# A transformer block with routed experts: the routing plan made in two parts, all expert activations on ScalarE

## The diff under test

The routing groups become (0-5), (5-10), (10-15) and (15-25) tiles. A plan for tiles 0 to 14 alone (`plan_a`, 34 pieces) is made on VectorE between the pieces of the attention steps, eight pieces a step instead of five, and covers the first 8 slots, which hold full chunks only. The last group of ten tiles is routed, and the plan for all the rest made (`plan_b`, 33 pieces), within slots 1 to 5 by `fill`: 4, 8 and 2 pieces at three places of a slot. The first 8 slots of the program have slot numbers known when it is built. All eight activations of a slot are ScalarE's; the scaling of the expert biases moves from VectorE to GpSimd. Token rows of tiles 15 to 24 are stored once early, before they are final, and again when routed. The working buffers move.

```diff
+GROUPS = [(0, 5), (5, 10), (10, 15), (15, NT)]
+TA = 15
+CA = 8
+CB = SLOTS - CA
-ROUTE_STEP = [last_batch(U * g + U - 1) + 3 for g in range(NG)]
+ROUTE_STEP = [last_batch(t1 - 1) + 3 for t0, t1 in GROUPS[:-1]]
+PLAN_STEP = ROUTE_STEP[-1] + 3
...
 # SyncE
+                if b == 16:
+                    sp.dma_start(rows_by_tile[:, TA:NT, :], X[:, TA:NT, :]).then_inc(rest_stored, 16)
...
             for e in range(2, E):
+                if e == 4:
+                    sp.wait_ge(xsw_ready, 2)
+                    store_rows(NG - 1)
+                if e == 6:
+                    sp.wait_ge(tok_ready, 2)
                 load_w1(e)
                 load_w2(e)
...
 # GpSimd, in the first stage
+                if i in (B - 2, B - 1):
+                    gather_rows(0, i - B + 2)
...
 # TensorE
+            def count_experts(n, bk, t1):
+                pe.wait_ge(route_done, n + 3)
+                oh = OH[:, :, 0:t1]
+                mm(PS[:, bk, 0:E * t1], ones_b[:, :], oh, start=True, stop=True).then_inc(count_done, 1)
+                mm(PS[:, bk, 200:200 + E * t1], tri[:, :], oh, start=True, stop=True).then_inc(count_done, 1)
+            def invert_plan(bk, at0, t1, width):
+                pe.wait_ge(place_ready, t1 // U)
+                for t in range(t1):
+                    last = mm(PS[:, bk, at0:at0 + 2 * width], place[:, t, :], carry[:, t, 0:2 * width], start=(t == 0), stop=(t == t1 - 1))
+                last.then_inc(inv_done, 1)
             for i in range(STEPS1):
                 if i < B:
                     scores(i)
+                if i == B - 2:
+                    invert_plan(1, 400, TA, CA)
...
+                if i == PLAN_STEP - 1:
+                    pe.wait_ge(dve_w, 1)
+                    count_experts(0, 1, TA)
+                if i == B:
+                    turn_rows(0)
...
-            keep_busy(45)
...
             def step2(g, j):              # slot s = 2g+j; "before" is slot s-1
+                if before: h_products(s-1)
+                if isinstance(g, int) and 2 * g + j == 6:
+                    invert_plan(3, 0, NT, CB)
+                if now ...: turn_rows(now[0])
+                if before: y_products(s-1, e)
+                if isinstance(g, int) and 2 * g + j == 2:
+                    count_experts(1, 2, NT)
...
 # ScalarE, in a slot
-                    ge(act, h0_done, s + 1)
-                    for c in range(HC // 2):
-                        last = nc.scalar.activation(hT[:, c, :], PS[:, 0, c * P:(c + 1) * P], ACT.Relu, bias=b1s[:, r, c:c + 1])
-                    last.then_inc(hT0_ready, 1)
+                    for half, (done, ready) in enumerate(((h0_done, hT0_ready), (h1_done, hT1_ready))):
+                        ge(act, done, s + 1)
+                        for c in range(HC // 2):
+                            n = half * HC // 2 + c
+                            last = nc.scalar.activation(hT[:, n, :], PS[:, half, c * P:(c + 1) * P], ACT.Relu, bias=b1s[:, r, n:n + 1])
+                        last.then_inc(ready, 1)
+                if isinstance(g, int) and 2 * g + j == 1:
+                    act.wait_ge(route_seq, LINKS * (NG - 1) + 2)
+                    nc.scalar.activation(rt[:, 1, :], rt[:, 0, :], ACT.Exp).then_inc(rexp_done, 1)
...
 # VectorE, in the first stage (after g < NG - 2, which keeps five pieces a step)
+                    elif i >= start:
+                        first = 8 * (i - start) + (0, 2, 3, 5, 6)[slot]
+                        for piece in range(first, first + (2, 1, 2, 1, 2)[slot]):
+                            if piece <= LINKS:
+                                route(g, piece)
+                            elif piece - LINKS - 1 < PLAN_A:
+                                plan_a(piece - LINKS - 1)
+                if i == B - 2:
+                    tokens_a()
+                if i == B:
+                    first_slot()
...
 # VectorE, in a slot
+            def step2(g, j):
+                    e = take_rows(s, sg, r)
+                    ge_alone(dve, h0_done, s)
+                    ge_alone(dve, expert_ready, e + 1)
+                    copy_weights(s, e, 0)
+                fill(g, 4)
+                    ge_alone(dve, h1_done, s)
+                    copy_weights(s, e, 1)
+                fill(g, 8)
+                if isinstance(g, int) and 2 * g + j == 6:
+                    tokens_b()
+                if before:
                     ge(dve, y_done, s + 1)
                     v.scalar_tensor_tensor(ysb[:, r, :], PS[:, 4, 0:D], tg[:, 2:3], b2_bc[:, e, :], ALU.mult, ALU.add).then_inc(y_ready, 1)
+                fill(g, 2)
+            steps(dve, step2, 2, SLOTS, ends=2, head=7)
```

More of the change, by code:

```diff
@@ L29 @@
 U = 5
-NG = NT // U
+GROUPS = [(0, 5), (5, 10), (10, 15), (15, NT)]
+NG = len(GROUPS)
+GMAX = 10
+TA = 15
+CA = 8
+CB = SLOTS - CA
+FAR = 8192.0
 CTX = KC * SK + 3 * D
@@ L59 @@
 BACK_STEP = [None, 5, 14]
-ROUTE_STEP = [last_batch(U * g + U - 1) + 3 for g in range(NG)]
+ROUTE_STEP = [last_batch(t1 - 1) + 3 for t0, t1 in GROUPS[:-1]]
+GROUP_OF = {t: g for g, (t0, t1) in enumerate(GROUPS) for t in range(t0, t1)}
+PLAN_STEP = ROUTE_STEP[-1] + 3
 STEPS1 = B + 3
@@ L192, in flamingo_kernel @@
         M, NG8 = view(MN, 0, KC, D), view(MN, KC * D, KC, D + E)
[L194 to L206, removed]
+        PLAN = 6 * EW
+        cum, cex, acc, far = [view(W1A, PLAN + i * E * NT, E * NT) for i in range(4)]
+        le = view(W1A, PLAN + 4 * E * NT, SLOTS, E)
+        carry = view(W1A, PLAN + 1056, NT, 2 * SLOTS, dt=BF16)
+        place = view(W1A, PLAN + 1856, NT, P, dt=BF16)
+        xs_first = [view(W1A, 4 * EW + r * ROW, ROW) for r in range(2)]
+        xs_later = [view(WK, 4096, ROW), view(MN, 3 * D, ROW)]
+        w1s = [view(WK, 0, HID), view(WK, 1536, HID)]
+        xsT = view(WK, 1024, KC, P)
+        xsw = view(WK, 1280, D)
+        hT = view(WK, 2560, HC, P)
+        ysb = view(WK, 3584, 2, D)
+        b1s = view(WK, 4416, 2, HC)
+        gamma_bc, beta_bc, gb2_bc = [view(MN, i * D, D) for i in range(3)]
         ring3 = [W1A[:, r * CTX:(r + 1) * CTX] for r in range(RING3)]
@@ L299, in behind, with steps @@
             return unroll * g + r, g, r
-        def steps(eng, step, unroll, total, ends=1):
-            for g in range(ends):
+        def steps(eng, step, unroll, total, ends=1, head=None):
+            head = head or ends
+            for g in range(head):
                 for j in range(unroll):
                     step(g, j)
-            with eng.Fori(ends, total // unroll) as g:
+            with eng.Fori(head, total // unroll) as g:
                 for j in range(unroll):
@@ L310, in steps, with planned_first, rows_in @@
                     step(g, j)
+        def planned_first(s):
+            return isinstance(s, int) and s < CA
+        def rows_in(s, r):
+            return xs_first[r] if isinstance(s, int) and s < 2 else xs_later[r]
         def tile_at(step, lag):
@@ L482, in _, with gather_later @@
                         regroup(n)
[L484 to L496, removed]
+            def gather_later(g, j):
+                if not (isinstance(g, int) and g == 0):
+                    gather_rows(g, j)
+            steps(pool, gather_later, 2, SLOTS, head=5)
             for s in y_stored:
@@ L576, in _, with transposes @@
             last.then_inc(gate_t, 1)
+            def transposes(b_, src, n_rows, n):
+                for c in range(n):
+                    last = nc.tensor.transpose(PS[:, b_, c * n_rows:(c + 1) * n_rows],
+                                               src[0:n_rows, c * P:(c + 1) * P], ident[0:n_rows, 0:n_rows])
+                return last
             def scales_by_band():
@@ L691, in _ @@
-            last.then_inc(inv_done, 1)
-            pe.wait_ge(tok_ready, 1)
-            keep_busy(45)
[L694 to L700, removed]
-            def step2(g, j):
[L704 to L711, removed]
-                            for c in range(HC // 2):
[L713 to L742, removed]
-                        pe.sem_inc(y_done, 1)
@@ L744, in _, with h_products @@
-            steps(pe, step2, 2, SLOTS)
+            pe.wait_ge(tok_ready, 1)
+            pe.wait_ge(plan_seq, SEQ_A)
+            def h_products(s):
+                ge(pe, xsT_ready, s + 1)
+                for half, done in enumerate((h0_done, h1_done)):
+                    ge(pe, w1_ready, 2 * s + half + 1)
+                    for c in range(HC // 2):
+                        for k in range(KC):
+                            cols = slice((half * HC // 2 + c) * P, (half * HC // 2 + c + 1) * P)
+                            last = mm(PS[:, half, c * P:(c + 1) * P], w1s[k][:, cols], xsT[:, k, :], start=(k == 0), stop=(k == KC - 1))
+                    last.then_inc(done, 1)
@@ new lines, in y_products @@
+            def y_products(s, e):
+                ge(pe, y_ready, s)
+                for half, ready in enumerate((hT0_ready, hT1_ready)):
+                    ge(pe, ready, s + 1)
```

(208 more changed lines are left out.)

275 lines of the change are left out of this document (149 added, 126 removed).

## The computation

```python
# x: (32, 100, 256) = 3200 tokens, ctx: (32, 361, 256); all float32
x = x + tanh(g_xattn[0]) * cross_attention(layernorm(x), ctx, ctx, low-rank weights)   # softmax over 361 keys
x = x + tanh(g_ffn[0])   * experts(layernorm(x))
x = x + tanh(g_xattn[1]) * linear_attention(layernorm(x), ctx, ctx)
x = x + tanh(g_ffn[1])   * quantised_ffn(layernorm(x))

def experts(x):                       # 8 experts, 256 -> 1024 -> 256
    scores = softmax(x @ gate_w.T + gate_b)
    topk_scores, topk_idx = top_k(scores, 2)
    out = zeros
    for i in range(8):                # a later expert overwrites an earlier one
        wi = weight of expert i (0 if not among the two)
        h = relu((x * wi) @ w1[i].T + b1[i])
        out = where(wi > 0, h @ w2[i].T + b2[i], out)
    return out
```

## The kernel as it stood

| | before |
|---|---|
| median of 3 runs | 635.53 us (634.82 to 638.93) |
| profiled execution's own time, its span | 632.04 us, 630.3 us |
| TensorE matmul busy (share of span) | 563.0 us (89%) |
| VectorE busy | 387.7 us (62%) |
| ScalarE busy | 273.7 us (43%) |
| GpSimd busy | 192.6 us (31%) |
| mean granted TensorE clock | 0.953 of full |

### One profiled run, no edit

The page is one execution under the profiler, slowest core; times in us unless marked ns, Lnnn a source line. Parts: engine busy times, 40 slices in busy tenths (PEclk is TensorE's granted clock), DMA queues, the critical chain, the costliest instruction groups (busy, mean ns, idle before and its releaser), DMA issues.

```text
span 630.3 us, 13296 instructions
## 1 busy us (share of the span) xinstructions
PE 563.0 (89%) x4090; PEld 499.2 (79%) x4113; DVE 387.7 (62%) x1191; ACT 273.7 (43%) x674; POOL 192.6 (31%) x394
## 2 busy tenths in 40 slices
PE   9999999999529999999999999708799999999985
PEld 7888888888418999999999999607678888888863
DVE  3675656666684554445454444531778888888884
ACT  2435545644101211122211112212578888888875
POOL 2113111010103111112111111016657766776441
PEclk8999999999859999999999999957999999999999
DMA  8996778754117882111111111148745556551000
GB/s 317 398 411 220 258 255 290 229 165 121 42 42 261 336 322 58 33 39 37 41 34 33 33 33 42 33 131 310 299 136 176 183 146 209 157 182 35 27 18 33
DMA packets 28412, 96.57 MB, mean 153 GB/s; under 512 B 3833, under 2 KB 14752, under 8 KB 25424
## 3 DMA queue, kind: packets, MB, share of 16 engines
q1 hardware_dynamic: 19392, 82.85, 36.7%
q0 software_dynamic: 2864, 7.53, 4.6%
q10 hardware_dynamic: 6112, 5.63, 2.6%
HBM read 85.21 MB, written 10.79 MB: 152 GB/s over the span
## 4 chain that ended last, share of the span: by engine, by line
PE 76%; DVE 11%; issue 4%; ACT 3%; DMA 2%; POOL 2%; DVEq 1%; PEldq 0%; SPq 0%; ACTq 0%; POOLq 0%
PE PS L715 17%; PE PS L737 16%; PE PS L624 7%; PE PS L604 6%; PE PS L756 5%; PE PS L766 4%; PE PS L595 4%; PE PS L635 4%; DVE W2A L1353 2%; PE PS L803 2%; PE PS L698 2%; PE PS L782 2%; PE PS L816 2%; PE PS L613 1%; PE PS L637 1%
## 5 line engine op out<-in xcount | busy, mean ns | idle before, releaser
L737 PE MATMUL PS<-W2A,WK 128*128 x464 | 105.0, 379 | 0.0
L824 ACT ACTIVATE WK<-PS 128x200 f32<-128x200 f32 (+2 forms) x162 | 50.1, 336 | 121.8 <-PE PS L698 46.1
L923 ACT ACTIVATE WK<-PS,WK 128x128 f32<-128x128 f32 x128 | 36.6, 368 | 151.4 <-PE PS L715 142.0
L737 PEld LDWEIGHTS PS<-W2A,WK 128*128 128x128 f32 x464 | 85.9, 190 | 10.5
L715 PE MATMUL PS<-WK 128*128 128x128 f32 x464 | 91.0, 278 | 1.2 <-DVE MN L1271 1.2
L715 PE MATMUL PS<-WK,MN 128*128 128x128 f32 x464 | 89.7, 275 | 0.0
L715 PEld LDWEIGHTS PS<-WK 128*128 128x128 f32 x464 | 71.5, 192 | 5.3 <-issue 3.2
L715 PEld LDWEIGHTS PS<-WK,MN 128*128 128x128 f32 x464 | 70.5, 192 | 0.0
L492 POOL COPY idx_c<-tok_u 128x1 uint32 (+1 forms) x32 | 5.8, 183 | 170.9 <-DVE WK L1264 151.7
L1291 DVE SCALAR_TENSOR_TENSOR WK<-PS,tg,b_bc 128x256 f32<-128x256 f32 x32 | 15.5, 483 | 58.0 <-PE PS L737 57.6
L766 PE MATMUL PS<-W2A,W1A 128*128 128x100 f32 (+1 forms) x384 | 47.9, 275 | 2.7 <-ACT W2A L824 2.7
(11 more groups left out here) (216 smaller groups left out, 1158.9 us busy)
## 6 DMA issues: line engine op xcount, KB each, us to landing
W1A<-in_ctx_pack SPq DMA_DIRECT2D x44, 745.0 KB, 4.9
W2A<-in_ctx_pack SPq DMA_DIRECT2D x20, 745.0 KB, 5.2
W1A<-in_w1m SPq DMA_DIRECT2D x8, 1024.0 KB, 6.5
W2A<-in_w2m SPq DMA_DIRECT2D x8, 1024.0 KB, 7.6
slot_outputs<-WK ACTq DMA_DIRECT2D x32, 128.0 KB, 1.7
out<-W2A SPq DMA_DIRECT2D x25, 128.0 KB, 4.3
token_rows<-X SPq DMA_DIRECT2D x3, 645.0 KB, 7.1
X<-in_x SPq DMA_DIRECT2D x1, 1677.0 KB, 18.6
```

Source lines behind the costliest of these rows:

```text
L737: last = mm(PS[:, 4, 0:D], hT[:, c, :], W2[:, e, c, :], start=(c == 0), stop=(c == HC - 1))
L824: return nc.scalar.activation(dst, src, ACT.Copy, **kw)
L923: last = nc.scalar.activation(hT[:, c, :], PS[:, 0, c * P:(c + 1) * P], ACT.Relu, bias=b1s[:, r, c:c + 1])
```

## Forecast, written ahead of the run

TensorE was taken to set the pace in the attention and expert stages, waiting on VectorE's chain between them: 635.5 - 26.9 + 1 + 2.5 + 1.5 + 1.5 = 615.1, given as 614 us, range 608 to 622.

## Timing with the edit

The edit saved 3.7% of the run time.

| | before | after |
|---|---|---|
| median | 636.51 us (634.82 to 638.93, 4 runs) | 612.54 us (611.15 to 616.95, 4 runs) |
| profiled execution's own time, its span | 632.04 us, 630.3 us | 611.54 us, 609.8 us |

The ratio is 0.9628, with a 95% interval of 0.958 to 0.9676: 21 to 27 us faster, 24 by the medians. The two profiled executions differ by 20.5 us.

A forecast was written before the change was run, and what follows sets the result against it.

The forecast's parts named there:

- The way it could have come out slower: VectorE's inserted links hold up its other work, nothing hidden: 10 us early and 19 us late return, about 640 us; chance 0.03.
- Where VectorE had room: Expert slots: moving activations to ScalarE frees 5.0 us a slot, 25 in five, against about 6 of routing and 12.5 of plan.
- the price in the first stage: First stage: VectorE has 3 us in 10 free, and the early plan in eight steps adds 1.5 us.
- TensorE's extra work: TensorE inverts 40 tiles instead of 25 and counts twice, on its path: about 2 us, with counts 2.5.
- I allow 1.5 us of stalls there: Slots 1 to 5, with late routing and plan: the links fit narrowly into VectorE's freed time, costing 1.5 us.
- upper guesses: The allowances added in the sum were called upper guesses, so 614 us was forecast instead of the summed 615.1.
- the hole (0.8): Between last projection and first expert product: the 26.9 us wait shrinks to under 1 us, entered as 1.
- The sum's own drop: Whole kernel: the forecast's terms added up, from 635.5 us before to 615.1 us after.

## Review

### Why the prediction was right, and which term was too small

**What the gain is.** The main cause of the measured 24 us (636.51 to 612.54) is that TensorE no longer waits for VectorE's routing and planning between the attention and the expert stage. In the trace of before 26.96 us lie between the last projection and the first expert product; after the change 0.16 us. Two runs tell this from the rest of the change. With the activations alone moved to ScalarE in the old kernel the time was 636.17 us beside 634.5, and the hole still 27 us. With the whole change but each plan made in one block, TensorE waited 10.78, 3.45 and 9.08 us for VectorE and the time was 638.36 us: everything given back.

**The way it could have come out slower** was stated as nothing hidden, 10 us of early and 19 us of late links returning, about 640 us. The run with the plans in blocks is that case: 638 us, with 10.8 us of waits for the early links and 12.5 for the late ones. There 34 early links in a row took 10.0 us. The Trainium skill, page "VectorE: DVE Perf Modes", section "The DRAIN you can't avoid", says that eight copies with a semaphore after each took as long as eight with one behind the last. This trace fits it, though no run here leaves the semaphores out: those links were 9.0 us of busy time, so only some 30 ns a link lay between them. Interleaving neither shortened nor lengthened the links' own work, 9.0 us early and 16.0 late in both kernels; it only put it where another engine is working.

**Where VectorE had room.** The prediction took the room from windows: 3 us free in 10 in the first stage, and 5.0 of a 7.2 us slot once its four activations a slot had gone. That the links fit was right, and the price in the first stage was about as allowed: 1.24 us at the first count against 1.5. That the slots would hold the links with no more than 1.5 us of stalls was not, as told below. The Trainium skill's page "Perfetto Trace Analysis", section "Optimization Strategy", says that interleaving regimes may help where the most-contended engine changes over time. This kernel is a plain case: before the change TensorE was busy in 60 of 60 us in the slots and in 1.2 of 15 in the hole (170 to 185 us), while VectorE was busy 29 of 60 in the slots and 13.2 of those 15 in the hole.

**TensorE's extra work was oversized.** The 40 inversions and two counts were put at 2.5 us; they measure 0.36 + 0.62 us for the inversions and about 0.2 for each count, 1.4 in all. The estimate scaled a row of five products of 64 columns at half clock (0.46 us); the new ones have 16 and 48 columns and came to 24 and 25 ns each. How much of the difference is the width and how much the short row was not tried.

**The step that failed was "I allow 1.5 us of stalls there"**, for the slots in which the late routing and plan are made. The first six slots grew by 4.7 us, 0.8 of it TensorE's own extra products, so the stalls were 3.9 us. The prediction had called its allowances upper guesses; this one was not. That the sum held is luck: this error, 2.4 us, is set off by the inversions and the second count (1.3 too much; the first count lies in the 1.24 us above), the hole (0.8) and the first stage (0.3). The sum's own drop, 20.4 us, is that of the two profiled executions (20.5); no term explains the other 3.5 us between the medians, and runs of one kernel lie 4 to 6 us apart.

The allowance had compared VectorE's free time in a slot with the length of the links, and that comparison doesn't see order. Between slots 1 and 2 VectorE stood 0.97 us waiting for a count that TensorE makes behind slot 1's last product, then made two links and loaded an expert number into a register. So it evicted slot 1 only 2.3 us after slot 2's first product, and scaled the rows of slot 3 behind that. TensorE turns these rows and then loads an expert number of its own ahead of the slot's second products; here that load, started late, took 1.22 us where 0.30 is usual, and the second products came 1.33 us late. With two links of each slot moved behind the eviction the load (0.91 us) ran under the first products, slot 2 fell from 8.9 to 7.5 us and the first six from 48.5 to 46.8. With ScalarE's store moved out of the way the activations came earlier, but the load was as late and took 1.27 us, and slot 2 did not change. With two experts' weight transfers started later the load took 0.76 us and slot 2 was 0.5 us shorter. Each of these slot times is from one trace. About 2 us of the stalls stay, some of them by the same order: in slot 4 TensorE waits 0.22 us for the scaled rows and 0.42 more while it loads the expert number behind them. They were not taken apart further.

**The activations' move** serves the planned slots only. With half of them back on VectorE the first six slots took 52.0 us instead of 48.5, in one trace each, and the slots after them 7.24 to 7.46 instead of 7.24 to 7.40.

### What to carry to other kernels

A chain of short dependent instructions costs its whole length where the engine it feeds has nothing to do, and little where its links are spread under work that another engine limits; look for the part of the data (here the first 15 of 25 tiles) that lets the next stage start. Whether it fits is not only a sum of free time: put no link that waits for the other engine's last work of a slot ahead of anything that engine needs for the next. Where a wait stays after what the trace names as its end has moved, look at what the waiting engine itself does ahead of that work; here it was a register load. Then test the spread against the same links in one block, which prices the hiding by itself.

### What was not expected of the hardware

The same work at the start of the program runs at different speeds. Windows from 20 to 25 us, first of the changed kernel, then of the one with ScalarE's store moved; the two differ only in the expert stage.

```profile
20.00:25.00 5.00, 4.53 (x34) 3.76 (x34) 2.71 (x11) 2.42 (x8) 1.85 (x2) 1.00 0.98 405
```

```profile
20.00:25.00 5.00, 5.00 (x17) 3.98 (x16) 1.94 (x7) 0.82 (x3) 0.00 (x0) 0.50 0.98 404
```

The granted clock is 1.00 in one and 0.50 in the other, after five microseconds at 1.00 and at 0.93 in which TensorE was busy 4.53 of 5 us in both. The same eight products, in the chain of each, show what that does:

```profile
17.84 1.83 PE PS L739 x8
```

```profile
22.80 3.55 PE PS L739 x8
```

A granted clock of 0.50 and of 1.00 are the two levels, 1.2 and 2.4 GHz, that the Trainium skill's page "TensorE: Matmul & The Clock Gate" names in its section "What's actually happening". The second execution was 3.3 us behind where this stretch begins (18.92 against 15.59 us) and 6.7 behind where it ends (26.99 against 20.32), as it still is at the first expert product (176.19 against 169.52). So about half of the 6.7 us fell at the lower clock; the half before it came at a granted clock of 1.00 from 5 to 15 us and was not taken apart. Why one execution fell and another didn't isn't known from these runs. The difference is of the size of the scatter in the times (611 to 617 us for the changed kernel), so differences of a few microseconds were read inside the traces, from the first product of slot 0 to that of slot 6.

The second surprise is how long loading one number into a register can take. In the changed kernel the loads of an expert number mostly took about 0.30 us, on TensorE and on VectorE; in slot 2 TensorE's took 1.22 and VectorE's two 0.92 and 1.33 us, of which 0.76 and 0.94 lie on the chain.
